# Diffusion layers of a graph network: mask row sums by one-hot products on TensorE

### What does this kernel compute?

```python
for l in range(N_LAYERS):          # 3
    f1 = relu(x[row] @ nb_W[l] + nb_b[l])
    f2 = relu(x[col] @ self_W[l] + self_b[l])
    h = relu(concatenate([f1, f2], axis=1) @ att1_W[l] + att1_b[l])
    log_alpha = (h @ att2_W[l] + att2_b[l])[:, 0]
    mask = clip(sigmoid(log_alpha) * (ZETA - GAMMA) + GAMMA, 0.0, 1.0)
    rowsum = segment_sum(mask, row, num_segments=n) + 1e-06
    d_inv_sqrt = clip(rowsum ** (-0.5), 0.0, 10.0)
    vals = mask * d_inv_sqrt[row] * d_inv_sqrt[col]
    x = segment_sum(vals[:, None] * x[col], row, num_segments=n)
    out = out + x
```

### Which lines change?

The four phases between the passes give way to one. In the first pass VectorE makes two one-hot maps of each edge's source node after the logits of a tile (low digit, 128 wide, and high digit, 98 wide, compared with a row of numbers in PSUM), ScalarE takes the sigmoid of the tile's logits and multiplies the high-digit maps by the masks, one of 28 columns at a time, and TensorE adds 28 products of maps to one [128 x 98] sum in PSUM that stands through the pass. `norms_of` computes the norms from it, already in digit form. The transposition back to the nodes' order goes through memory beside the second pass. `column_lists`, which runs once, also cuts the source nodes into digits. The maps of the destination in the first layer have one buffer instead of two.

```diff
-def edge_logits(c, l, order, logit):
+def edge_logits(c, l, order, mask, row_sums):
...
+        iota = c.ps("iota", [P, P], ctx=ctx)
+        nothing = c.sb("nothing", [P, P], ctx=ctx)
+        own_low = c.sb("own_low", [P, K, P], ctx=ctx)
+        own_high = c.sb("own_high", [P, K, NC], BF16, ctx)
+        masked = c.sb("masked", [P, K, NC], ctx=ctx)
+        mask_now = c.sb("mask_now", [P, K], ctx=ctx)
         if maps:
-            low = [c.sb(f"low{s}", [P, K * P], BF16, ctx) for s in range(2)]
-            high = [c.sb(f"high{s}", [NC, K * P], BF16, ctx) for s in range(2)]
-        per = 2 * (D + 4)
+            low = c.sb("low", [P, K * P], BF16, ctx)
+            high = c.sb("high", [NC, K * P], BF16, ctx)
...
+                def stage(i, s):
+                    here = bass.ds(2 * K * i + s * K, K)
+
+                    act.wait_ge(c.gathered[s].sem, c.gathered[s].at(16 * K * i))
+                    act.wait_ge(c.computed[s].sem, c.computed[s].at(i))
+                    nc.scalar.activation(index[s][:], c.from_dst[:, here], ACT.Copy).then_inc(c.staged[s].sem, 1)
+                    nc.scalar.activation(keep[s][:], order.keep[:, here], ACT.Copy).then_inc(c.staged[s].sem, 1)
+
+                def squash(i, s):
+                    here = bass.ds(2 * K * i + s * K, K)
+
+                    act.wait_ge(c.computed[s].sem, c.computed[s].at(i + 1))
+                    nc.scalar.activation(mask[:, here], mask[:, here], ACT.Sigmoid, bias=c.b2[l][:])\
+                        .then_inc(c.compared.sem, 1)
+
+                def weigh(i, s):
+                    t = 2 * i + s
+
+                    act.wait_ge(c.chosen.sem, c.chosen.at(t + 1))
+                    act.wait_ge(c.tallied.sem, c.tallied.at(t))
+                    for k in range(K):
+                        last = nc.scalar.activation(masked[:, k, :], own_high[:, k, :], ACT.Copy, scale=mask_now[:, k:k + 1])
+                    last.then_inc(c.summed.sem, 1)
+
+                stage(0, 0)
+                with act.Fori(0, EIT - 1) as i:
+                    stage(i, 1)
+                    squash(i, 0)
+                    weigh(i, 0)
+                    stage(i + 1, 0)
+                    squash(i, 1)
+                    weigh(i, 1)
...
                             sp.sem_inc(c.sp_turn.sem, 1)
-                            sp.dma_start(low[s][:], everywhere(c.lows_d, at, P)).then_inc(c.fetched[s].sem, 16)
-                            sp.dma_start(high[s][:], everywhere(c.highs_d, at, NC)).then_inc(c.fetched[s].sem, 16)
+                            sp.dma_start(low[:], everywhere(c.lows_d, at, P)).then_inc(c.fetched[s].sem, 16)
+                            sp.dma_start(high[:], everywhere(c.highs_d, at, NC)).then_inc(c.fetched[s].sem, 16)
...
+            @block.tensor
+            def _(pe):
+                pe.wait_ge(c.dve_gave.sem, c.dve_gave.at(1))
+                pe.sem_inc(c.pe_turn.sem, 1)
+                nc.tensor.matmul(row_sums[:, 0:NC], nothing[:], nothing[:, 0:NC], start=True, stop=False,
+                                 skip_group_check=True)
+                with pe.Fori(0, 2 * EIT) as t:
+
+                    pe.wait_ge(c.summed.sem, c.summed.at(t + 1))
+                    pe.sem_inc(c.pe_turn.sem, 1)
+                    for k in range(K):
+                        last = nc.tensor.matmul(row_sums[:, 0:NC], own_low[:, k, :], masked[:, k, :],
+                                                start=False, stop=False, skip_group_check=True)
+                    last.then_inc(c.tallied.sem, 1)
+                nc.tensor.matmul(row_sums[:, 0:NC], nothing[:], nothing[:, 0:NC], start=False, stop=True,
+                                 skip_group_check=True).then_inc(c.pe_gave.sem, 1)
+
...
+                st.mark(nc.vector.memset(nothing[:], 0.0))
                 st.then(nc.vector.memset(carry[:], 0.0))
...
-                            nc.vector.tensor_scalar(low[s][:], low[s][:], c.lane[:], None, ALU.is_equal)
-                            nc.vector.tensor_scalar(high[s][:], high[s][:], c.lane[0:NC, :], -BIG, ALU.not_equal, ALU.mult)\
+                            nc.vector.tensor_scalar(low[:], low[:], c.lane[:], None, ALU.is_equal)
+                            nc.vector.tensor_scalar(high[:], high[:], c.lane[0:NC, :], -BIG, ALU.not_equal, ALU.mult)\
...
-                        st.then(nc.vector.tensor_reduce(logit[:, bass.ds(2 * K * i + s * K, K)], fill[s][:], AX_X, ALU.add))
+                        here = bass.ds(2 * K * i + s * K, K)
+                        st.then(nc.vector.tensor_reduce(mask[:, here], fill[s][:], AX_X, ALU.add))
                         dve.sem_inc(c.computed[s].sem, 1)
+
+                        dve.wait_ge(c.tallied.sem, c.tallied.at(2 * i + s))
+                        nc.vector.tensor_tensor(own_low[:], spread(c.src_low[:, here][:, :, None], [P, K, P]),
+                                                spread(iota[:][:, None, :], [P, K, P]), ALU.is_equal)
+
+                        dve.wait_ge(c.summed.sem, c.summed.at(2 * i + s))
+                        nc.vector.tensor_tensor(own_high[:], spread(c.src_high[:, here][:, :, None], [P, K, NC]),
+                                                spread(iota[:, 0:NC][:, None, :], [P, K, NC]), ALU.is_equal)
+
+                        dve.wait_ge(c.compared.sem, c.compared.at(2 * i + (s + 1)))
+                        st.then(nc.vector.tensor_scalar(mask[:, here], mask[:, here], ZETA - GAMMA, GAMMA, ALU.mult, ALU.add))
+                        nc.vector.tensor_scalar(mask_now[:], mask[:, here], 0.0, 1.0, ALU.max, ALU.min)\
+                            .then_inc(c.chosen.sem, 1)
+                        st.then(nc.vector.tensor_scalar(mask[:, here], mask[:, here], 0.0, 1.0, ALU.max, ALU.min))
                 st.close(EIT)
         for s in range(2):
             c.gathered[s].counted(16 * K * EIT)
...
-def column_lists(c):
+def column_lists(c, order):
...
+        recs = c.sb("recs", [P, EC, 2], I32, ctx)
...
+                sp.dma_start(recs[:], records(order.list)).then_inc(c.moved.sem, 16)
+                c.moved.counted(16)
...
+                cut_digits(nc, st, digits, part[:], c.from_dst[:])
+                dve.wait_ge(c.moved.sem, c.moved.at(16))
+                for to, op, by in ((c.src_high, ALU.arith_shift_right, LOGB), (c.src_low, ALU.bitwise_and, P - 1)):
+                    st.then(nc.vector.tensor_scalar(part[:], recs[:, :, 0], by, None, op))
+                    st.then(nc.vector.tensor_copy(to[:], part[:]))
...
+def norms_of(c, row_sums, by_digits, pieces):
+
+
+    with ExitStack() as ctx:
+        rest = c.sb("rest", [P, NC], ctx=ctx)
+
+        def work(nc, st, by_act):
+            st.then(nc.vector.tensor_scalar(by_digits[:], row_sums[:, 0:NC], 1e-6, None, ALU.add))
+            by_act(ACT.Sqrt, by_digits[:], by_digits[:])
+            st.then(nc.vector.reciprocal(by_digits[:], by_digits[:]))
+            st.then(nc.vector.tensor_scalar(by_digits[:], by_digits[:], 0.0, 10.0, ALU.max, ALU.min))
+            st.then(nc.vector.tensor_copy(pieces[:, 0, :], by_digits[:]))
+            st.then(nc.vector.tensor_tensor(rest[:], by_digits[:], pieces[:, 0, :], ALU.subtract))
+            st.then(nc.vector.tensor_copy(pieces[:, 1, :], rest[:]))
+            st.then(nc.vector.tensor_tensor(rest[:], rest[:], pieces[:, 1, :], ALU.subtract))
+            st.then(nc.vector.tensor_copy(pieces[:, 2, :], rest[:]))
+
+        vector_phase(c, work)
...
                     act.wait_ge(c.copied[s].sem, c.copied[s].at(i + 1))
-                    act.dma_start(out[:, bass.ds(2 * K * i + s * K, K), :], sums[s][:]).then_inc(c.stored[s].sem, 16)
+                    act.dma_start(out[:, bass.ds(2 * K * i + s * K, K), :], sums[s]).then_inc(c.stored[s].sem, 16)
+
...
+            @block.gpsimd
+            def _(pool):
+
+                pool.wait_ge(c.act_gave.sem, c.act_gave.at(1))
+                pool.dma_start(c.norm_d.rearrange("(h l) -> h l", l=P), blocks[:]).then_inc(c.moved_by_pool.sem, 16)
+                pool.wait_ge(c.moved_by_pool.sem, c.moved_by_pool.at(16))
+                pool.dma_start(norm[:].rearrange("p c a -> p (c a)"), c.norm_d.rearrange("(p n) -> p n", n=NC))\
+                    .then_inc(c.moved_by_pool.sem, 16)
+                pool.wait_ge(c.moved_by_pool.sem, c.moved_by_pool.at(32))
...
+                nc.tensor.transpose(turn[:], by_digits[:], c.ident[:]).then_inc(c.pe_gave.sem, 1)
...
         y = c.sb("y", [P, NC, D], ctx=ctx)
         mask = c.sb("mask", [P, EC], ctx=ctx)
         norm = c.sb("norm", [P, NC, 1], ctx=ctx)
-        mask_carry = c.sb("mask_carry", [P, 1], ctx=ctx)
+        by_digits = c.sb("by_digits", [P, NC], ctx=ctx)
         bn = [P, NC, D]
         pieces = c.sb("pieces", [P, 3, NC], BF16, ctx)
-        column_lists(c)
+        c.src_high = c.sb("src_high", [P, EC], BF16, ctx)
+        c.src_low = c.sb("src_low", [P, EC], BF16, ctx)
+        column_lists(c, order)
```

(88 more changed lines are left out.)

### Where does the old version spend its time?

How to read it: one execution, slowest core, us unless ns; L and a number is a source line. 1 busy time by engine, 2 the same in 40 slices (tenths; PEclk the granted TensorE clock), 3 DMA queues, 4 the chain that set the end, 5 groups by cost and what they waited for, 6 DMA issues and landing times. The chain is left out here.

```text
span 22093.8 us, 169337 instructions
## 1 busy us (share of the span) xinstructions
PE 4195.7 (19%) x40127; PEld 3349.2 (15%) x40127; DVE 11655.4 (53%) x30742; ACT 4618.3 (21%) x6161; POOL 13296.2 (60%) x14057
## 2 busy tenths in 40 slices
PE   2666400000003100033000251000540002560001
PEld 2444300000002100022000251000530002520001
DVE  7888633323332488874555574454745454723333
ACT  0444300000000488841000250000630001610000
POOL 0677677767774566634777416777147775117775
PEclk7888755555555555555555675555765555755555
DMA  3111122212221244423666563333744334722221
GB/s 131 45 48 45 47 53 53 51 48 53 51 53 28 76 149 150 150 98 96 191 189 188 184 242 94 103 103 97 260 132 105 104 103 130 275 101 52 51 53 37
DMA packets 1356382, 2328.45 MB, mean 105 GB/s; under 512 B 973753, under 2 KB 987628, under 8 KB 1343772
## 3 DMA queue, kind: packets, MB, share of 16 engines
q1 hardware_dynamic: 876668, 1339.96, 18.5%
q0 software_dynamic: 447392, 568.69, 11.9%
q10 hardware_dynamic: 32256, 419.08, 4.7%
HBM read 1339.42 MB, written 987.31 MB: 105 GB/s over the span
## 5 line engine op out<-in xcount | busy, mean ns | idle before, releaser
L1167 POOL DMA_INDIRECT rows<-table,index x4704 | 4440.9, 944 | 2006.5 <-issue 1500.0
L2238 POOL DMA_INDIRECT rows<-table,index x4704 | 4501.5, 957 | 1534.7 <-issue 1504.3
L1189 DVE TENSOR_TENSOR_SCAN rows<-keep,carry,rows 128x28 f32<-128x28 f32 x10752 | 1930.7, 257 | 4015.3 <-DMA rows<-table,index 4015.3
L2292 DVE TENSOR_TENSOR_SCAN own<-keep,carry,fill 128x28 f32<-128x28 f32 x10752 | 1930.6, 264 | 766.6 <-DMA fill<-fill 766.6
L1003 POOL DMA_INDIRECT src_spare<-send,rank_i x1568 | 1508.9, 962 | 1082.3 <-DVE rank_i L917 595.5
L1244 POOL DMA_INDIRECT rows<-scanned,index x588 | 558.2, 949 | 2125.0 <-ACT index L1232 1947.7
L1660 POOL DMA_INDIRECT rows<-table,index x1568 | 1484.1, 947 | 533.1 <-issue 488.4
L1270 PE MATMUL extra<-carry,spills 128*128 128x64 f32 x1176 | 270.6, 423 | 6592.8 <-DVE spills L1253 6592.8
L2303 DVE TENSOR_TENSOR fill<-rows,own 128x1792 f32<-128x1792 f32 x168 | 339.5, 2021 | 2114.1 <-DMA rows<-table,index 2114.1
L1270 PE MATMUL extra<-mask_carry,spills 128*128 128x1 f32 x588 | 130.9, 351 | 6405.8 <-DVE spills L1253 6405.8
L2224 ACT ACTIVATE index<-from_dst 128x28 int32 x168 | 38.0, 226 | 5874.6 <-DVEq L2308 5766.2
(11 more groups left out here) (362 smaller groups left out, 16072.7 us busy)
## 6 DMA issues: line engine op xcount, KB each, us to landing
scanned<-sums ACTq DMA_DIRECT2D x56, 4620.0 KB
rows<-table,index POOLq DMA_INDIRECT x10976
scanned<-rows SPq DMA_DIRECT2D x168, 896.0 KB
fill<-fill SPq DMA_DIRECT2D x168, 896.0 KB, 9.9
xrows<-rows SPq DMA_DIRECT2D x168, 896.0 KB
rows<-xrows SPq DMA_DIRECT2D x168, 896.0 KB, 4.6
low<-low_maps SPq DMA_DIRECT2D x168, 896.0 KB
scanned<-sums ACTq DMA_DIRECT2D x168, 896.0 KB
```

The lines of the kernel that those rows point to most:

```text
L1167: pool.indirect_dma_start(out=rows[s][:, k, :], out_offset=None, in_=table, in_offset=at_rows(index[s][:, k:k + 1])).then_inc(c.gathered[s ...
L1189: st.mark(nc.vector.tensor_tensor_scan(rows[s][:, :, f], keep[s][:], rows[s][:, :, f], carry[:, f:f + 1], ALU.mult, ALU.add))
L2238: pool.indirect_dma_start(out=rows[s][:, k, :], out_offset=None, in_=c.table2, in_offset=at_rows(index[s][:, k:k + 1])).then_inc(c.gathere ...
L2292: st.mark(nc.vector.tensor_tensor_scan(own[:, :, f], keep[s][:], fill[s][:, :, f], carry[:, f:f + 1], ALU.mult, ALU.add))
```

### How long did it take before?

| | us |
|---|---|
| median of three executions | 22078.99 (22074.15 to 22095.32) |
| the profiled execution | 22095.81 |
| its span | 22093.8 |
| busy: GpSimd | 13296.2 (60%) |
| busy: VectorE | 11655.4 (53%) |
| busy: ScalarE | 4618.3 (21%) |
| busy: TensorE matmul | 4195.7 (19%) |

### Did it help?

Run time went down by 1.6%.

The changed kernel takes 21740.52 us (median, 21724.42 to 21746.15) beside 22077.86 us for the kernel before; the ratio over all their runs is 0.9844, with a 95% interval from 0.9827 to 0.9862 (the two medians alone give 0.9847). The profiled execution has a span of 21744.4 us, 349.4 us less than the one of before.

The account below looks back on a forecast made before the run. GpSimd's gathers were taken to set the first passes' pace, with the stretch between passes on the path; 357 us saved there less about 12 us for source digits gave 345 us less, predicted 21,740 us, 8 in 10 between 21,670 and 21,880.

Parts of the forecast that it names:

- the gathers set the pace of the pass: First passes: GpSimd's 28 gathers take 945 ns each, 35.4 us a tile, so the pass was expected to keep its period.
- VectorE would keep about 5 us of slack: First passes: the comparisons add some 8 us a tile to VectorE, inside its 13.1 us wait for gathered rows.
- the round over the engines takes 28 us: First passes: VectorE over ScalarE and TensorE back to VectorE, about 28 us a tile, still under 35.4; also the last tile's tail.
- the term that was too large: TensorE's 28 products of a tile in the first passes, put at 12.5 us from 3.12 / 7 us each.
- one phase with its barriers takes 9 us: Between first and second pass: one phase of small operations, a guess of 9 us, beside the tail of about 28 us.
- 357 us saved: Between the passes: 37 us replace 156.6 us, saving about 119 us in each of three layers, 357 in all.
- The source digits: Cutting the source digits once: four operations on 1568 elements at 1.8 us each and a load, about 12 us.
- the comparisons would not hold up GpSimd: First passes: gathers beside the kernel's float32 reductions show no stretch, so a hold-up by the new comparisons was held unlikely.
- the case that the prediction set aside at 1,180 us: Comparisons hold up GpSimd their whole 7 us in 168 tiles: about 22,900 us; held unlikely, slower by over 0.2% given 0.07.

### Why was the prediction right, and where its reasons missed?

**The main cause.** The change takes 127 us out of each layer's stretch between the first and the second pass (156.3 us before, 29.1 after, on the mean of three), 381.6 us in all, and puts its new work where it costs little but the last tile's tail: with the row sums left out of the passes the stretches fell to 6.3 us, and the passes by no more than 0.1 us a tile. 133 us of each old stretch were one phase, the gather of the running sums at each node's last edge: the kernel before without that phase alone took 402.7 us less (21699.55 beside 22102.21 us on the same chip). The measured gain is 337 us by the medians and 349 by the profiled executions; between 381.6 and 349 stand 5.4 us ahead of the first pass, where the source digits are cut, 9.7 in the first passes, and 17.3 us of other stretches behind them, 11.5 of it an unchanged projection that ran at a lower granted clock (0.50 beside 0.92 in the middle of it).

**That the gathers set the pace of the pass: right.** GpSimd's 28 gathers of a tile keep 946 ns each with 0.3 us between them, and the pass's tiles keep their median period of 35.1 us in the second and third layer. With both comparisons made twice, 7 us more of VectorE in every tile, the kernel took 21747.16 us, no more than the changed kernel within the interval, and its passes were not longer.

**That VectorE would keep about 5 us of slack: mis-sized.** It kept 9.4 us a tile. The prediction took 8 us of new work from the 13.1 us wait for the gathered rows, and overlooked that VectorE had a second wait in each tile, 4.5 us (251.8 us over 56 tiles) for the loaded half of the source node before its scans. The new work stands right there and took that wait first; it fell to 0.5 us. The two waits together went from 17.6 to 9.9 us: the 7.7 us between them are the new work, 6.9 us of comparisons and the short mask operations behind them.

**That the round over the engines takes 28 us: right in kind, a little long.** VectorE's 7.2, ScalarE's 7.6 and TensorE's 8.3 us make 24 us with the steps between them. TensorE was the term that was too large, 12.5 us, scaled from the old small products, seven in 3.12 us, of which each showed as two instructions, 0.21 us apart. What it missed was the clock and not the columns (98 instead of one). The old products ran at a granted clock of 0.50 throughout, the lower of the two levels (1.2 and 2.4 GHz). In the first layer's last tile TensorE had been idle for 26.7 us, and its first products also start 0.21 us apart at 0.50; while it works on them without a pause the granted clock rises, and from 12384.0 us on, at 1.00, they start 0.11 us apart. So the 56 instructions took 8.3 us there, and 8.2 to 9.8 us over all tiles.

**That one phase with its barriers takes 9 us: too long by 4.** It runs from the end of the last product, 12388.5, to the first instruction of the second pass at 12393.4. With the tail this makes 29 instead of 37 us, and so 382 instead of 357 us saved. The source digits cost 6.7 instead of 12 us (their phase took 20.2 us, 13.6 before): the four operations on 1568 elements run at 0.98 us each, not 1.8, and the wait for their load is 2.7 us. These errors, some 30 us in the change's favour, were nearly cancelled by the 9.7 and 17.3 us named above. That the forecast of 21,740 us met the measured 21740.52 to within 1 us is luck; its terms were not that good.

**That the comparisons would not hold up GpSimd: right outcome, incomplete reason.** The prediction argued that gathers beside the kernel's float32 reductions show no stretch, unlike those beside the first layer's map comparisons. For the new comparisons, what keeps the gathers free is where the operands lie. With the one row of numbers in SBUF instead of PSUM, and the comparisons as long as before, gathers beside them took 3.77 and 2.62 us instead of 0.94, likewise in every tile in which gathers were still to run (165 of 168), and the kernel took 22479.03 us, slower than before the change (ratio 1.0167, interval 1.015 to 1.0184). So the case that the prediction set aside at 1,180 us was one operand away, at 714 us by the two ratios (1.0167 and 0.9844 of 22102 us). The prediction's evidence could not show this: the reductions have one input, and the long additions and products before them read one of their two from PSUM (`own`, `w2`). The Trainium skill's page "SBUF — State Buffer", section "Who interferes with whom", says that a VectorE instruction with two SBUF inputs contends with a GpSimd instruction that reads SBUF, and that one with at most one SBUF input, outside the two-port modes, does not. By that rule both runs come out as measured if GpSimd reads SBUF for a gather, and for the comparisons the traces agree: 3.77 us with two inputs in SBUF, 0.94 with one. That it is the indices which GpSimd reads there is likely, but no run separates it. Beside the scans, which also have two inputs in SBUF but take 0.26 us each on the mean, no gather took over 1.06 us, so a cost is shown for the two long operations alone.

### What carries over to other kernels?

A serial phase between two pipelined passes is worth its whole length, so look first for work that can move into the idle time of an engine that the pass does not wait for; add up all of that engine's waits in a tile, not only the largest. The price of moving is the chain of the last tile over all engines, counted once a pass. Where GpSimd issues the gathers that set the pace, keep one input of every long VectorE operation in PSUM, and test that placement by itself: here it was worth over 700 us, twice the whole gain. One long input in SBUF was not always harmless: beside the first layer's map comparisons, which read a single map and one number a partition, a gather took 1.78 us in one tile and 1.45 in another.

### What did the runs show of the hardware that was not expected?

- A gather beside a long VectorE comparison with both inputs in SBUF is not slowed in proportion but held: it ends about 0.8 us after the comparison does (0.81 to 0.83 us in all 330 cases), though the held ones took from 2.6 to 4.6 us. In the tile shown the two held gathers lost 4.5 us, and not the 6.9 us that the comparisons last: the gather under way when the first comparison began ran on. The short scans, which also read two inputs from SBUF, 64 in 11.5 us, leave the gathers beside them at 0.94 to 1.06 us.
- ScalarE loads a table of 1.28 us before every second tile's sigmoid and again before one index copy in every second tile: the profiled execution has 196 table loads where the one before had 37. Nothing shows that it reaches the path: ScalarE stands idle for most of the tile, and the load and the sigmoid end while VectorE still compares.
- The same projection in unchanged code took 35.3 to 61.8 us in six profiled executions, with a granted clock of 1.00 in the middle of the fastest, 0.92 in the kernel before and 0.50 in the changed kernel; 26 us are 0.1% of this kernel's time, the size of some effects that one would want to read.
